# Routed experts of a mixture layer: rounds of two units instead of four, two buffers instead of four

### Which function is being tuned?

```python
x = x + _layernorm(_L0_attn_ref(_layernorm(x), ...))
x = x + _layernorm(_L0_ffn_ref(_layernorm(x), ...))

# in _L0_ffn_ref: xf is 4096 x 256, E = 32, TOP_K = 6, I = 128, H = 256
scores = sigmoid(xf @ gate_weight.T)
...                                   # 4 of 8 groups, then the 6 best experts
combine = zeros((T, E)).at[arange(T)[:, None], topk_idx].add(tw)

def expert_step(acc, inp):
    gu, dn, c = inp
    g = xf @ gu[:I].T
    u = xf @ gu[I:].T
    o = silu(g) * u @ dn.T
    return (acc + c[:, None] * o, None)
routed, _ = lax.scan(expert_step, zeros_like(xf), (experts_gate_up, experts_down, combine.T))
```

### Which lines change?

A round has two units. Rows, weights and outputs have two buffers each. The weights of a unit come in two transfers, one for the up part and one for the down part, each issued when its part of the buffer is free. VectorE writes the scatter indices and row weights of unit X one round of its pass later (behind taking x of unit X+2), so that it waits there for the output buffer. GpSimd tells that the outputs of unit X-1 have landed after the second scatter of unit X; before, it told that of unit X-2 after all three scatters of unit X.

```diff
     CHOICES = TOP_EXPERTS
     MAX_UNITS = T * CHOICES // N_UNIT + N_ROUTED
     LIST = MAX_UNITS + 1
-    GROUP = 4
-    SPARE = GROUP - 1
+    GROUP = 2
+    SPARE = 3
     rows_dram = nc.dram_tensor("rows_scratch", [N_ROUTED * REGION + SPARE * N_UNIT, ROW], F32, kind="Internal").ap()
 
     y_dram = nc.dram_tensor("y_scratch", [T * CHOICES + (N_ROUTED + SPARE) * N_UNIT, D], F32, kind="Internal").ap()
...
         x1 = tensor(whole, "x1", [P, NT, D])
         shared = tensor(whole, "shared", [P, NT, D])
 
-        first_loaded = {f"{what}_loaded{k}": sem(whole, f"first_{what}_loaded{k}") for what in ("rows", "w")
+        first_loaded = {f"{what}_loaded{k}": sem(whole, f"first_{what}_loaded{k}") for what in ("rows", "w", "wd")
                         for k in range(2)}
 
         with ExitStack() as attn:
...
 
             first_w = over("first_w", [P, 2, DC + 1, 2 * I], F32, u_blk)
             first_rows = [over(f"first_rows{k}", [P, UT, ROW], F32, o_w[k]) for k in range(2)]
-            spare_table = over("spare_table", [P, (MULTIPLES + 3) * N_ROUTED], F32, uv_w[0])
+            spare_table = over("spare_table", [P, (MULTIPLES + 4) * N_ROUTED], F32, uv_w[0])
             ready = """stats_ready norm_ready xn_ready proj_done
                 small_a small_b uv_loaded o_loaded uv_hi uv_lo w_hi w_lo consts_ready
                 v_f32_ready v_hi_ready rope_loaded q_hi_ready k_hi_ready u_loaded scores_ready squared
...
                     rows_.append(sp.value_load(unit_table[0:1, 1, k:k + 1], min_val=0,
                                                max_val=N_ROUTED * REGION + (SPARE - 1) * N_UNIT))
                     expert = sp.value_load(unit_table[0:1, 0, k:k + 1], min_val=0, max_val=N_ROUTED - 1)
-                    sp.dma_start(first_w[:, k], expert_w[bass.ds(expert, 1)].rearrange("e p c n -> p (e c) n")
-                                 ).then_inc(first_loaded[f"w_loaded{k}"], 16)
+                    for what, cs in (("w", slice(0, DC)), ("wd", slice(DC, DC + 1))):
+                        sp.dma_start(first_w[:, k, cs], expert_w[bass.ds(expert, 1), :, cs].rearrange("e p c n -> p (e c) n")
+                                     ).then_inc(first_loaded[f"{what}_loaded{k}"], 16)
                 sp.wait_ge(Z["row_free"], TB * NBLK + AHEAD)
                 for k in range(2):
                     sp.dma_start(first_rows[k][:], rows_dram[bass.ds(rows_[k], N_UNIT), :]
...
                                                        ALU.mult, ALU.add))
                     dve.tensor_scalar(unit_first, unit_first, 0.0, None, ALU.max).then_inc(Z["units_ready"], 1)
 
-                    some_ = some[:, 0:MAX_UNITS // GROUP]
+                    some_ = spare_table[:, (MULTIPLES + 2) * N_ROUTED:(MULTIPLES + 2) * N_ROUTED + MAX_UNITS // GROUP]
                     step.then(dve.tensor_tensor(some_, unit_ids[:, 0:MAX_UNITS:GROUP], a[:, N_ROUTED - 1:N_ROUTED]
                                                 .to_broadcast([P, MAX_UNITS // GROUP]), ALU.is_lt))
                     step.then(dve.tensor_reduce(few[:, 0, 0:1], some_, AX_X, ALU.add))
...
             sb("rows_hole", [P, (home[o_w[1].name] + EC * D * 4 - nc.sbuf_base) // 4])
             uT = two_pairs("uT", [P, DC, N_UNIT])
             y_out = [sb(f"y_out{k}", [P, UT, D]) for k in range(Y_RING)]
-            w_raw = [first_w[:, 0], first_w[:, 1]] + [sb(f"w_raw{k}", [P, DC + 1, 2 * I])[:] for k in (2, 3)]
-            x_rows = [*first_rows, *[sb(f"x_rows{k}", [P, UT, ROW]) for k in (2, 3)]]
+            w_raw = [first_w[:, 0], first_w[:, 1]]
+            x_rows = first_rows
             unit_act = two("unit_act", [P, N_UNIT])
             meta = two("meta", [P, UT, 2])
             y_index = [sb(f"y_index{k}", [P, UT], U32) for k in range(Y_RING)]
...
             warm = sb("warm", [P, 1])
             assert nc.sbuf_base <= home[u_blk.name] and home[o_w[0].name] >= home[unit_pair[1][1].name] + N_UNIT * 4
             ready = """x_hi x_lo up_hi silu_ready act_hi warmed""".split()
-            ready += [f"{what}_loaded{k}" for what in ("rows", "w") for k in (2, 3)]
             ahead = """y_free placed x_turned x_kept up_lo down_hi down_lo up_ready product_ready act_lo
                 y_ready y_taken""".split()
             scattered = [f"y_scattered{k}" for k in range(Y_RING)]
...
                     sp.dma_start(x_rows[k][:], rows_.rearrange("(p t) d -> p t d", p=P)
                                  ).then_inc(M[f"rows_loaded{k}"], 16)
 
+                def load_weights(X, k, w):
+
+                    sp.wait_ge(M["up_hi"], X - GROUP + 1)
+                    sp.wait_ge(M["up_lo"], X - GROUP + 1 + AHEAD)
+                    settled(sp)
+                    sp.dma_start(w_raw[k][:, 0:DC], w[:, 0:DC]).then_inc(M[f"w_loaded{k}"], 16)
+                    sp.wait_ge(M["down_hi"], X - GROUP + 1 + AHEAD)
+                    sp.wait_ge(M["down_lo"], X - GROUP + 1 + AHEAD)
+                    settled(sp)
+                    sp.dma_start(w_raw[k][:, DC:], w[:, DC:]).then_inc(M[f"wd_loaded{k}"], 16)
+
                 def load_unit(X, k):
                     row = sp.value_load(unit_table[0:1, 1, bass.ds(X, 1)], min_val=0,
                                         max_val=N_ROUTED * REGION + (SPARE - 1) * N_UNIT)
                     expert = sp.value_load(unit_table[0:1, 0, bass.ds(X, 1)], min_val=0, max_val=N_ROUTED - 1)
                     load_rows(X, k, rows_dram[bass.ds(row, N_UNIT), :])
-                    sp.wait_ge(M["down_hi"], X - GROUP + 1 + AHEAD)
-                    sp.wait_ge(M["down_lo"], X - GROUP + 1 + AHEAD)
-                    settled(sp)
-                    sp.dma_start(w_raw[k], expert_w[bass.ds(expert, 1)].rearrange("e p c n -> p (e c) n")
-                                 ).then_inc(M[f"w_loaded{k}"], 16)
+                    load_weights(X, k, expert_w[bass.ds(expert, 1)].rearrange("e p c n -> p (e c) n"))
 
 
                 more = more_groups(sp)
                 with sp.Fori(0, more) as m:
                     for k in range(2, GROUP + 2):
                         load_unit(m * GROUP + k, k % GROUP)
-                for k in range(2, GROUP):
-                    load_unit(more * GROUP + k, k)
-
                 X = more * GROUP + GROUP
                 load_rows(X, 0, rows_dram[N_ROUTED * REGION:N_ROUTED * REGION + N_UNIT, :])
-                sp.wait_ge(M["down_hi"], X - GROUP + 1 + AHEAD)
-                sp.wait_ge(M["down_lo"], X - GROUP + 1 + AHEAD)
-                settled(sp)
-                sp.dma_start(w_raw[0], expert_w[0]).then_inc(M["w_loaded0"], 16)
+                load_weights(X, 0, expert_w[0])
 
             @block.gpsimd
             def _(pool):
-                def scatter(X, m, k):
+                def scatter(X, m, k, before=None):
 
                     for t in range(UT):
                         pool.wait_ge(M["y_taken"], UT * X + t + 1 + AHEAD)
                         settled(pool)
                         pool.indirect_dma_start(y_dram, bass.IndirectOffsetOnAxis(ap=y_index[k][:, t:t + 1], axis=0),
                                                 y_out[k][:, t, :], None).then_inc(M[scattered[k]], 16)
-
-                def free(m, k):
-
-                    pool.wait_ge(M[scattered[k]], 16 * UT * (m + 1))
-                    pool.sem_inc(M["y_free"], 1)
+                        if before is not None and t == 1:
+                            pool.wait_ge(M[scattered[1 - k]], 16 * UT * (before + 1))
+                            pool.sem_inc(M["y_free"], 1)
 
                 more = more_groups(pool)
-                for k in range(GROUP):
-                    scatter(k, 0, k)
-                    if k >= 2:
-                        free(0, k - 2)
+                scatter(0, 0, 0)
+                scatter(1, 0, 1, 0)
                 with pool.Fori(0, more) as i:
-                    for k in range(GROUP):
-                        scatter(i * GROUP + GROUP + k, i + 1, k)
-                        free(i + 1 if k >= 2 else i, (k - 2) % GROUP)
+                    scatter(i * GROUP + GROUP, i + 1, 0, i)
+                    scatter(i * GROUP + GROUP + 1, i + 1, 1, i + 1)
                 for k in range(GROUP):
                     pool.wait_ge(M[scattered[k]], 16 * UT * (more + 1))
 
...
                     act.activation(w_up[k % 2][0][:], w_raw[k][:, 0:DC, :], ACT.Copy).then_inc(M["up_hi"], 1)
 
                 def split_down(X, m, k):
+                    act.wait_ge(M[f"wd_loaded{k}"], 16 * m + 16)
                     act.wait_ge(M["y_ready"], 2 * (X - 1) + AHEAD)
                     act.activation(w_down[k % 2][0][:], w_raw[k][:, DC, :], ACT.Copy).then_inc(M["down_hi"], 1)
 
...
                         dve.wait_ge(M["x_hi"], DC * X + c + 1)
                         dve.tensor_tensor(uT[k % 2][1][:, c, :], bank[4 + c][:, 0:N_UNIT], uT[k % 2][0][:, c, :].bitcast(F32),
                                           ALU.subtract).then_inc(M["x_lo"], 1)
+
+                def keep_meta(X, m, k):
```

(7 more changed lines are left out.)

### What did one profiled run look like?

The page is one execution under the profiler, slowest core; times in us unless marked ns, Lnnn a source line. Parts: engine busy times, 40 slices in busy tenths (PEclk is TensorE's granted clock), DMA queues, the critical chain, the costliest instruction groups (busy, mean ns, idle before and its releaser), DMA issues. The chain is left out here.

```text
span 1186.4 us, 21724 instructions
## 1 busy us (share of the span) xinstructions
PE 1088.7 (92%) x5802; PEld 916.2 (77%) x5802; DVE 763.4 (64%) x2030; ACT 761.5 (64%) x1502; POOL 552.7 (47%) x660
## 2 busy tenths in 40 slices
PE   3999999998999999999989889599999999998586
PEld 3778888877887788888778778499999999997232
DVE  4962344655559743655455666378888888887387
ACT  3766646554657666475546466389999899998022
POOL 3300010453336006363523576457777777777254
PEclk9999999999999999999999999899999999999798
DMA  5457001022224494031322532499999899995797
GB/s 175 142 184 242 36 1 41 32 113 84 74 77 162 175 311 175 34 139 66 119 80 75 209 136 101 143 326 318 319 327 323 302 319 324 320 324 204 310 418 277
DMA packets 79616, 223.58 MB, mean 188 GB/s; under 512 B 13730, under 2 KB 35618, under 8 KB 76962
## 3 DMA queue, kind: packets, MB, share of 16 engines
q1 hardware_dynamic: 53042, 146.11, 36.5%
q0 software_dynamic: 20736, 62.94, 13.4%
q10 hardware_dynamic: 5776, 13.76, 3.1%
HBM read 143.08 MB, written 96.89 MB: 202 GB/s over the span
## 5 line engine op out<-in xcount | busy, mean ns | idle before, releaser
L1599 POOL DMA_INDIRECT y_scratch<-y_out,y_index x240 | 237.9, 991 | 103.0 <-ACT y_out L1701 53.8
L1168 DVE TENSOR_TENSOR s_pairs<-s_f,s_pairs 128x512 fp32r<-128x512 f32 x128 | 88.6, 692 | 218.3 <-ACT s_pairs L854 216.8
L25 PE MATMUL bank<-s_pairs,v_hi 128*128 128x512 f32 x512 | 206.3, 403 | 15.5 <-DVE s_pairs L1168 8.8
L470 POOL DMA_INDIRECT rows_scratch<-token_rows,row_index x168 | 171.0, 1018 | 87.2 <-issue 44.3
L27 PE MATMUL bank<-s_pairs,v_lo 128*128 128x512 f32 x512 | 202.4, 395 | 0.0
L26 PE MATMUL bank<-s_pairs,v_hi 128*128 128x512 f32 x512 | 201.3, 393 | 0.0
L848 ACT ACTIVATE s_f<-bank,last_bias 128x512 f32<-128x512 f32 x120 | 82.5, 688 | 181.0 <-PE bank L27 180.9
L25 PEld LDWEIGHTS bank<-s_pairs,v_hi 128*128 128x128 f32 x512 | 97.0, 190 | 41.4 <-issue 15.3
L25 PE MATMUL bank<-uT_hi,w_up_hi 128*128 128x384 f32 x320 | 115.6, 361 | 4.1 <-DVE w_up_lo L1741 3.4
L27 PEld LDWEIGHTS bank<-s_pairs,v_lo 128*128 128x128 f32 x512 | 96.9, 189 | 22.2
L26 PEld LDWEIGHTS bank<-s_pairs,v_hi 128*128 128x128 f32 x512 | 97.1, 190 | 19.8
(11 more groups left out here) (295 smaller groups left out, 2706.4 us busy)
## 6 DMA issues: line engine op xcount, KB each, us to landing
y_in<-y_scratch SPq DMA_DIRECT2D x16, 1536.0 KB, 20.1
first_rows<-rows_scratch SPq DMA_DIRECT2D x41, 480.0 KB
x_rows<-rows_scratch SPq DMA_DIRECT2D x40, 480.0 KB
first_w<-in_expert_w SPq DMA_DIRECT2D x41, 384.0 KB
rows_scratch<-in_fill_rows SPq DMA_DIRECT2D x32, 480.0 KB, 11.4
w_raw<-in_expert_w SPq DMA_DIRECT2D x40, 384.0 KB
u_scratch<-u_blk ACTq DMA_DIRECT2D x8, 1024.0 KB, 4.4
u_blk<-u_scratch SPq DMA_DIRECT2D x8, 1024.0 KB, 4.9
```

The costliest lines, as they stand in the source:

```text
L25: pe.matmul(out, w[0], x[0], start=first, stop=False)
L470: pool.indirect_dma_start(rows_dram, bass.IndirectOffsetOnAxis(ap=row_index[slot(B)][:, t, c:c + 1], axis=0), token_rows[slot(B)][:, t, :] ...
L1168: dve.tensor_tensor(s_lo[j % 2], s_f32[:, j % 2, :], s_hi[j % 2].bitcast(F32), ALU.subtract).then_inc(Z["s_lo_ready"], 1)
L1599: pool.indirect_dma_start(y_dram, bass.IndirectOffsetOnAxis(ap=y_index[k][:, t:t + 1], axis=0), y_out[k][:, t, :], None).then_inc(M[scatte ...
```

### How fast was the old version?

| | |
|---|---|
| median of 3 runs | 1184.8 us (1183.76 to 1186.06) |
| profiled execution | 1188.21 us, span 1186.4 us |
| TensorE (PE), busy | 1088.7 us, 92% of the span |
| VectorE (DVE), ScalarE (ACT), GpSimd (POOL), busy | 763.4, 761.5 and 552.7 us |
| scatters of the routed loop (GpSimd, line 1599) | 240, three for each unit: 80 units |
| first scatter of the loop starts, last one ends | 780.04 and 1099.72 us |
| first load of the last stage is issued | 1104.17 us |

### Did it help?

Slower: a run takes 4.1% more time than it did.

| | before | after |
|---|---|---|
| median | 1185.09 us (1183.76 to 1186.06) | 1234.30 us (1233.02 to 1234.91) |
| ratio | | 1.0413 (95%: 1.0399 to 1.0428), slower |
| span of the profiled execution | 1186.4 us | 1232.1 us |
| scatters of the loop | 240 (80 units) | 234 (78 units) |
| first scatter's start to last scatter's start | 780.04 to 1098.76 us | 778.68 to 1145.62 us |

The change did save two units. But a unit takes 0.72 us longer: 0.72 x 77.67 = 56 us more, less two units at 4.00 us, is 48 us, and the loop's stretch indeed grew by 366.94 - 318.72 = 48.2 us. Nothing outside the loop explains the time.

A forecast was written before the change was run, and what follows sets the result against it. TensorE was taken as the first limit, with GpSimd right behind. From 1184.8 us, 7.7 us of padding came off and 2.5 us for VectorE's index copies were added: 1179.6, say 1180 us, between 1174 and 1204.

The forecast's parts named there:

- the order: VectorE, between taking x and splitting weights: two index copies add 0 to 0.1 us per unit, likeliest 0.03, +2.5 us.
- The padding: Units the loop executes: rounds of two execute 78 instead of 80, at even odds, saving 7.7 us.
- run 78: No follow-up run, but the verb and a unit count: the loop executes 78 units instead of 80, even odds, 7.7 us.
- The scatter's landing: GpSimd's wait for the previous unit's last scatter: landing takes 2 to 2.5 us, just hidden in 2.57 us.
- The rival of the forecast: Scatter under load lands in 2.9 us, each unit waits 0.3 us: 1209 us, or 1201 with two units less.
- The loads: Transfers of rows and weights into their buffers: they keep some 5.5 us to land and should make it.

### Why was the prediction wrong?

The forecast was 1180 us, a small gain; the kernel takes 1234.3 us, 4.13% more than before.

**The main cause of the outcome is VectorE's new order of work.** The meta copy takes a unit's scatter indices and row weights out of its rows, and needs the expert's number in a register; placing copies them to where GpSimd and ScalarE read them. Placing behind taking the next x means that VectorE waits for its own last copy, with nothing to compute, before it loads that register. With that order alone, in the kernel before with all its four buffers, the time went from 1188.0 to 1239.4 us, 0.64 us for each unit, and a unit took 4.64 us where the changed kernel's takes 4.72 and the old one's 4.00. That was a single execution; with two buffers for rows and weights besides, four executions took 1234.7 to 1241.8 us. VectorE's idle time ahead of the meta copy, 23.0 us in the old kernel's loop, was 92.0 us there and 89.1 us in the changed kernel. The forecast had put the order at 0.03 us for each unit, 2.5 us in all (0.03 x 80 is 2.4): it counted the two copies, 0.1 to 0.2 us, and no register load. This is the step that failed.

**What the load costs, and what not.** Before the change the load ran beneath 1.02 us of computing and only 0.23 us of idle time showed ahead of the meta copy; after it 1.29 us showed. The load itself took 0.30 and 0.63 us at the two places compared (medians 318 and 525 ns from 850 to 1050 us); why it is longer is open. With the load moved ahead of the placing, four buffers kept, the order costs 26 us instead of 51. So the load is half of the price or more, as it was still partly in the way there: 33.0 us of idle time showed ahead of the first placing copy. The rest is the wait between the last placing copy and the meta copy, 0.24 us, and the copies in a row. In the changed kernel a second load in a row added 42.6 us, 0.55 us for each of 78 units, which shows that this place is in the cycle. The Trainium skill, page "Perfetto Trace Analysis", section "Per-engine timelines", tells the two kinds apart: an engine's compute instruction is pushed into a wait queue and the sequencer goes on, while an instruction of the sequencer alone waits for its semaphores in the sequencer and holds back all behind it. The trace agrees for the load: it stands in the queue's records (DVEq), and starts 0.2 us after the copy it waits for ends. The Trainium skill, page "DMA: Bandwidth & Descriptors", section "Latency and other measured facts", gives `tensor_load` a floor of about 600 ns; here it took as little as 301 ns, so the measurement decides.

**The padding came true, on even odds.** The forecast gave one chance in two that the loop would run 78 units instead of 80, for 7.7 us. It does; the forecast took 3.83 us for a unit from one pass, and at the loop's mean of 4.00 it is 8 us, and the longer cycle takes back 56 us, seven times as much.

**The scatter's landing was mis-sized.** The forecast had 2 to 2.5 us under load, just inside the 2.57 us that two output buffers leave; it was drawn from one scatter on idle queues. Under load one was known to have landed 3.73 us after the end of its issue, and with VectorE's order alone, where no buffer was waited for, the profile gives 4.3 us as the median from issue to landing. Two output buffers alone cost 76 us (1261.6 us), of which up to 17 may go with a lower granted clock of TensorE, and GpSimd, once it has to wait, also needs some 0.8 us to go on where a wait already met costs 0.30 us. The rival of the forecast, a wait of 0.3 us for each unit for 1201 to 1209 us, named this mechanism, though it reached beyond the forecast's own range, which ended at 1204. It was still too small, and it isn't what comes first in the changed kernel. The Trainium skill, page "DMA: Bandwidth & Descriptors", section "Latency and other measured facts", says that HBM's latency and with it a DMA's completion grow under high load. The trace agrees in direction, about 1.0 us to the last byte on idle queues against 3.73 us to the word of the landing, though these are not the same end point.

**The loads were mis-sized too.** Rows and weights were given 5.5 us and said to make it. Alone, with two buffers and two transfers, they cost 32 us (1217.0 us): the rows of one unit took 5.24 us to come and had 4.26, as the program frees the row buffer only when VectorE has copied its meta part, and not when TensorE has turned it.

**Why the three don't add.** 51, 76 and 32 us alone would be 159 us; the change costs 49 with two units less, some 57 without that. Each is another chain of waits around the same pipeline, and they hide under one another. The order with two load buffers costs 53 us (1238.3 us), hardly more than the order alone. The order with two output buffers costs 71 us (1256.5 us), so about a quarter of the output buffers' 76 us still shows; in the changed kernel they are hidden better, with 0.09 us for each unit left over the order alone. That only two load buffers are filled there, and by smaller transfers, may be why, but no run tells that apart. The obvious mend fails: with the register load early the changed kernel isn't faster but slower (1262.1 to 1277.4 us in three of four executions, ratio to the old kernel 1.067). With the new order, the early load, four load buffers and two output buffers it was 1309.4 us, and there VectorE, early, waited 1.90 us for an output buffer: one cycle of 5.86 us was made of issue, landing and wake-up. Why an earlier VectorE gives a longer cycle than a late one is only argued: a scatter whose wait was missed is issued later, by the wake-up, and so lands later for the next one. Nor would the old order alone mend the change, it seems, as two output buffers with the old order took 1261.6 us, more than the whole change; the changed kernel with the placing back at the end of the pass wasn't tried, and neither were rounds of two alone.

### What carries over to other kernels?

Ask of each register load what stands ahead of it in the engine's program: here it left 0.23 us of idle time while the engine still had 1.02 us to compute, and 1.29 us once it stood behind a semaphore that the engine's own last instruction raises. Before the depth of a ring is halved, take the landing times of its transfers under load, with the issue and the wake-up of the engine that frees a buffer, and hold them against the cycle; here the landing at the idle end of the kernel, about 1.0 us, misled. And when several limits lie close together, test each alone and in pairs: undoing a part of the one that counts showed the next one here, and made the kernel slower.

### What did the runs show of the hardware?

- VectorE's register load from SBUF took 301 to 549 ns (median 350) in 850 to 900 us of the kernel before, and 484 to 775 ns (median 612) in the same stretch of the changed one, without the register operations around it. From 850 to 1050 us it was 301 to 1000 ns (median 318) and 302 to 775 ns (median 525).
- GpSimd's wait on a semaphore that is already met leaves 0.30 us between two scatters. One that isn't leaves some 0.8 us to the next scatter: 0.76 us from the index copy that heard of the landing at the same time (890.03 to 890.79 us in the run with the early load, four load buffers and two output buffers), and 0.79 us from the end of ScalarE's output (881.79 to 882.58 us in the changed kernel).
- With four buffers of everything and VectorE's new order, the median time of a scatter of the loop from issue to landing was 4.3 us.
- The issue of a scatter took 0.96 us mostly in the kernel before (median 960 ns of 240), but 1.3 us and more (median 1302 ns) in the run with the early load, four load buffers and two output buffers. What makes it longer is open.
